# The first pair of batch tiles gathers the rows of the one-hot table instead of picking them by matrix products

## What was changed

In the first pair of tiles (tiles 0 and 1) no table is picked: both PICKED tables are gathered, so that each of the two tiles has 27 gathers. The one-hot matrices and the picks of pair 0 are gone; those of the later pairs stay where they were. Table 2 is loaded behind all weights and split into halves in the second tile; b2, w3 and table 7 are loaded once the second tile's chunk 1 is transposed. The ids of the first picks are loaded by ScalarE.

```diff
--- before.py
+++ after.py
@@ -21,13 +21,14 @@
 TILES = BATCH // P
 
 
+
 PICKED = [7, 2]
 SECOND = [2, 4, 6, 7]
-GATHERED = [f for f in range(FEATURES) if f not in PICKED] + PICKED[:1]
-ORDER = GATHERED + PICKED[1:]
+GATHERED = [f for f in range(FEATURES) if f not in PICKED] + PICKED
+ORDER = GATHERED
 GATHERS = len(GATHERED)
 PICKED_AT = FEATURES - len(PICKED)
-SIZES = [4, 4, 4, 4, 4, 4, 2]
+SIZES = [4, 4, 4, 4, 4, 4, 3]
 CHUNK = max(SIZES)
 CHUNKS = [list(range(sum(SIZES[:q]), sum(SIZES[:q + 1]))) for q in range(len(SIZES))]
 assert sum(SIZES) == GATHERS
@@ -59,7 +60,6 @@
 SIDE = PICKED_AT - 1
 SIDE_BUFFERS = 2
 SIDE_IDS_AT_ONCE = 16
-TABLE_AFTER = 7
 W_AHEAD = 4
 
 PIECES = 4
@@ -116,6 +116,8 @@
 
 def picked_in(pair):
 
+    if pair == 0:
+        return []
     return [0, 1] if pair in SECOND else [1]
 
 
@@ -126,12 +128,9 @@
 
 def hots_in(tile, q):
 
-    if tile.t == 0:
-        pair, slots = 0, [2, 3, 4, 4]
-    elif tile.parity == 1 and tile.t + 1 < TILES:
-        pair, slots = tile.pair + 1, [1, 2, 4, 5]
-    else:
+    if tile.parity == 0 or tile.t + 1 == TILES:
         return []
+    pair, slots = tile.pair + 1, [1, 2, 4, 5]
     tables = picked_in(pair)
 
     blocks = [(k, part) for k in tables for part in range(TABLE_HOTS)]
@@ -141,12 +140,12 @@
 
 def picks_taken_after(tile, q):
 
-    return tile.parity == 0 and q == (NQ - 1 if tile.t == 0 else 1)
+    return tile.parity == 0 and tile.pair >= 1 and q == 1
 
 
 def rows_of(t, q):
 
-    return [f for f in CHUNKS[q] if not (f >= PICKED_AT and t // 2 in SECOND)]
+    return [f for f in CHUNKS[q] if f - PICKED_AT not in picked_in(t // 2)]
 
 
 def gathers_of(t, q):
@@ -292,9 +291,6 @@
                              weights[j].rearrange("(c p) n -> p c n", c=PIECES)
                              ).then_inc(w_loaded[j], 16)
 
-            def load_first_pick_ids():
-                sp.dma_start(pick_ids_sb[1][:, :], pick_ids[1, 0].partition_broadcast(P)).then_inc(pick_ids_loaded[1], 16)
-
             def load_table(k):
                 sp.dma_start(table_raw[k][:, :, :], picked_tables[k].rearrange("p (b d) -> p b d", b=ROW_BLOCKS)
                              ).then_inc(table_loaded[k], 16)
@@ -303,12 +299,7 @@
             sp.dma_start(ids_sb[:, GATHERS:], ids[:, GATHERS:]).then_inc(ids_loaded, 16)
             for j in range(W_PAIRS):
                 load_weights(j)
-                if j == TABLE_AFTER:
-                    load_first_pick_ids()
-                    load_table(1)
-            sp.dma_start(b2_sb[:, :], b2.partition_broadcast(P)).then_inc(small_loaded, 16)
-            sp.dma_start(w3_sb[:, :], w3.partition_broadcast(P)).then_inc(small_loaded, 16)
-
+            load_table(1)
             sp.dma_start(dense_sb[:, :], dense[:, :]).then_inc(dense_loaded, 16)
 
             def fetch_side_rows(i):
@@ -323,6 +314,10 @@
                         sp.dma_start(side_rows[i % SIDE_BUFFERS][at + p:at + p + 1, :], tables[SIDE][bass.ds(row, 1), :]
                                      ).then_inc(side_loaded[i], 16)
 
+
+            sp.wait_ge(transposed, tile_of(1).chunks(1))
+            sp.dma_start(b2_sb[:, :], b2.partition_broadcast(P)).then_inc(small_loaded, 16)
+            sp.dma_start(w3_sb[:, :], w3.partition_broadcast(P)).then_inc(small_loaded, 16)
             load_table(0)
             sp.dma_start(side_ids_sb[:, :], side_ids[:, :]).then_inc(side_ids_loaded, 16)
             sp.wait_ge(side_ids_loaded, 16)
@@ -376,8 +371,9 @@
                 nc.scalar.copy(w_hi[:, 2 * j:2 * j + 2, :], w_raw[:, 2 * j:2 * j + 2, :]).then_inc(w_hi_ready, 1)
 
             def load_pick_ids(pair, k):
-
-                act.wait_ge(hot_ready, hots_before(pair) * HOT_BLOCKS)
+                if pair >= 2:
+
+                    act.wait_ge(hot_ready, hots_before(pair) * HOT_BLOCKS)
                 act.dma_start(pick_ids_sb[k][:, :], pick_ids[k, pair].partition_broadcast(P)
                               ).then_inc(pick_ids_loaded[k], 16)
 
@@ -387,10 +383,10 @@
 
             def pick_halves_hi(pair):
 
-                act.wait_ge(pick_raw_ready, 2 * pair + 1)
-                if pair >= 1:
-
-                    act.wait_ge(pick_multiplied, 2 * pair)
+                act.wait_ge(pick_raw_ready, 2 * pair - 1)
+                if pair >= 2:
+
+                    act.wait_ge(pick_multiplied, 2 * pair - 2)
                 part = slice(picked_in(pair)[0] * PAIR, len(PICKED) * PAIR)
                 nc.scalar.copy(pick_hi[:, part], picks[:, part]).then_inc(pick_hi_ready, 1)
 
@@ -453,8 +449,8 @@
                     if n == 0:
                         for j in weights_after(q):
                             split_weights(j)
-                        if q == 2:
-                            split_table(1)
+                    if n == 1 and q == 0:
+                        split_table(1)
                     for j in late_weights_after(n, q):
                         split_weights(j)
                     if n == 2 and q == 3:
@@ -505,7 +501,7 @@
                                             None, ALU.is_equal).then_inc(hot_ready, 1)
 
             def pick_halves_lo(pair):
-                dve.wait_ge(pick_hi_ready, pair + 1)
+                dve.wait_ge(pick_hi_ready, pair)
                 part = slice(picked_in(pair)[0] * PAIR, len(PICKED) * PAIR)
                 nc.vector.tensor_tensor(pick_lo[:, part], picks[:, part], pick_hi[:, part].bitcast(F32),
                                         ALU.subtract).then_inc(pick_lo_ready, 1)
@@ -614,7 +610,7 @@
                     if prev is not None and q == 4:
                         extras_lo(prev, n)
                     embedding_raw(tile, q)
-                    if q == 0 and tile.parity == 1 or picks_taken_after(tile, q):
+                    if q == 0 and tile.parity == 1 and tile.pair >= 1 or picks_taken_after(tile, q):
                         pick_raw(tile)
                     if picks_taken_after(tile, q):
                         pick_halves_lo(tile.pair)
@@ -633,13 +629,9 @@
                         make_hot(pair, k, part, count)
                 q = NQ - 1
                 embedding_raw(tile, q)
-                if picks_taken_after(tile, q):
-                    pick_raw(tile)
                 if prev is not None and not last_tile:
                     h1_lo(prev, n)
                 embedding_lo(tile, q)
-                if picks_taken_after(tile, q):
-                    pick_halves_lo(tile.pair)
                 if n == 0:
                     for j in weights_after(q):
                         split_weights(j)
@@ -676,10 +668,10 @@
 
                 if part == 0:
                     pe.wait_ge(table_lo_ready[k], 1)
-                    if pair >= 1 and k == picked_in(pair)[0]:
-
-                        pe.wait_ge(pick_lo_ready, pair)
-                        pe.wait_ge(pick_raw_ready, 2 * pair)
+                    if pair >= 2 and k == picked_in(pair)[0]:
+
+                        pe.wait_ge(pick_lo_ready, pair - 1)
+                        pe.wait_ge(pick_raw_ready, 2 * pair - 2)
                 pe.wait_ge(hot_ready, (count + 1) * HOT_BLOCKS)
                 into = picks[:, k * PAIR:(k + 1) * PAIR]
                 for b in range(HOT_BLOCKS):
@@ -690,9 +682,7 @@
                 last.then_inc(hot_used, 1)
 
             def multiply_picks(tile):
-                if tile.t == 0:
-                    pe.wait_ge(w_lo_ready, FEATURES)
-                pe.wait_ge(pick_lo_ready, tile.pair + 1)
+                pe.wait_ge(pick_lo_ready, tile.pair)
                 for k in picked_in(tile.pair):
                     part = slice(k * PAIR + tile.parity * P, k * PAIR + (tile.parity + 1) * P)
                     block = PICKED_AT + k
@@ -724,7 +714,8 @@
             def products(tile, burst):
                 if burst == 0:
                     pe.wait_ge(raw_ready, tile.chunks(NQ - 1))
-                    pe.wait_ge(pick_raw_ready, tile.t + 1)
+                    if tile.pair >= 1:
+                        pe.wait_ge(pick_raw_ready, tile.t - 1)
                     if tile.t == 0:
 
                         pe.wait_ge(w_lo_ready, 2 * LATE - 4)
@@ -821,11 +812,9 @@
                     transpose_rows(tile, 1)
                 for q in range(NQ - 2 if n < TILES - 1 else NQ - 4):
                     multiply_rows(tile, q)
-                    hots = hots_in(tile, q)
                     if n == 0 and q == NQ - 3:
-
                         transpose_rows(tile, NQ - 2)
-                    for pair, k, part, count in hots:
+                    for pair, k, part, count in hots_in(tile, q):
                         pick_rows(pair, k, part, count)
                     if prev is not None:
                         if q == 0:
@@ -852,7 +841,8 @@
                 products(tile, 0)
                 transpose_rows(following, 0)
                 multiply_rows(tile, NQ - 1)
-                multiply_picks(tile)
+                if tile.pair >= 1:
+                    multiply_picks(tile)
```

## The program it belongs to

```python
e = jnp.stack([tbl_0[ids[:, 0]], ..., tbl_26[ids[:, 26]]], axis=1)      # 2048 x 27 x 128
interactions = jnp.einsum('bfd,bgd->bfg', e, e)[:, TRIU_I, TRIU_J]      # 351 per sample
h = jnp.concatenate([e.reshape(2048, -1), interactions, dense_ctx], axis=1)   # 2048 x 3823
h = jnp.maximum(h @ W_top1 + b_top1, 0.0)                               # W_top1 3823 x 512
h = jnp.maximum(h @ W_top2 + b_top2, 0.0)                               # W_top2 512 x 256
y = h @ W_top3
```

## Baseline

| what | value |
|---|---|
| median of three runs | 536.5 us |
| the profiled execution | 536.86 us |
| its span in the profile | 535.1 us |
| mean granted TensorE clock | 0.994 of full |
| TensorE matmul (PE) busy | 508.0 us, 95% |
| GpSimd (POOL) busy | 382.7 us, 72% |
| VectorE (DVE) busy | 263.1 us, 49% |
| gathers issued (line 358) | 401 |

### Its profile

The page is one execution under the profiler, slowest core; times in us unless marked ns, Lnnn a source line. Parts: engine busy times, 40 slices in busy tenths (PEclk is TensorE's granted clock), DMA queues, the critical chain, the costliest instruction groups (busy, mean ns, idle before and its releaser), DMA issues.

```text
span 535.1 us, 17293 instructions
## 1 busy us (share of the span) xinstructions
PE 508.0 (95%) x6440; PEld 415.5 (78%) x6440; DVE 263.1 (49%) x524; ACT 120.7 (23%) x215; POOL 382.7 (72%) x408
## 2 busy tenths in 40 slices
PE   0689999999999999999999999999999999999996
PEld 0577887778878788788887888788887888888874
DVE  2777635536354453536545452634636265354523
ACT  4974312211112111111211111121112112111111
POOL 6777777777777777777777777777777777777600
PEclk9979999999999999999999999999999999999999
DMA  8787232122222213222221223222232222222200
GB/s 269 242 254 201 55 74 57 52 53 57 67 55 55 58 51 77 57 56 54 61 64 52 57 57 71 57 57 54 57 74 56 56 58 51 57 57 55 54 2 2
DMA packets 26050, 39.50 MB, mean 74 GB/s; under 512 B 8151, under 2 KB 19294, under 8 KB 25966
## 3 DMA queue, kind: packets, MB, share of 16 engines
q0 software_dynamic: 12832, 26.31, 18.9%
q1 hardware_dynamic: 11550, 10.65, 6.5%
q10 hardware_dynamic: 1584, 1.44, 1.5%
HBM read 38.36 MB, written 0.01 MB: 72 GB/s over the span
## 4 chain that ended last, share of the span: by engine, by line
PE 66%; POOL 21%; issue 7%; DMA 3%; ACT 1%; DVE 1%; ACTq 0%; POOLq 0%; DVEq 0%
POOL rows L358 21%; PE acc L669 15%; PE acc L673 15%; PE acc L670 15%; PE trans L665 7%; PE gram L738 7%; DMA rows<-table,ids_sb 2%; PE picks L687 1%; PE picks L688 1%; PE misc L776 1%; PE misc L669 1%; PE misc L673 1%; PE misc L670 1%; PE misc L754 1%; DVE w_lo L484 0%
## 5 line engine op out<-in xcount | busy, mean ns | idle before, releaser
L358 POOL DMA_INDIRECT rows<-table,ids_sb x401 | 381.9, 952 | 123.2 <-issue 119.8
L669 PE MATMUL acc<-w_hi,emb_hi 128*128 128x512 f32 x408 | 172.8, 424 | 0.0
L673 PE MATMUL acc<-w_hi,emb_lo 128*128 128x512 f32 x408 | 162.9, 399 | 0.0
L670 PE MATMUL acc<-w_lo,emb_hi 128*128 128x512 f32 x408 | 162.4, 398 | 0.0
L542 DVE TENSOR_TENSOR emb_lo<-trans,emb_hi 128x512 fp32r<-128x512 f32 (+2 forms) x112 | 71.8, 641 | 182.2 <-ACT emb_hi L408 182.0
L408 ACT CAST emb_hi<-trans 128x512 fp32r<-128x512 f32 (+2 forms) x112 | 61.5, 550 | 336.3 <-PE trans L665 328.0
L673 PEld LDWEIGHTS acc<-w_hi,emb_lo 128*128 128x128 f32 x408 | 77.6, 190 | 19.3
L670 PEld LDWEIGHTS acc<-w_lo,emb_hi 128*128 128x128 f32 x408 | 78.1, 191 | 13.7
L669 PEld LDWEIGHTS acc<-w_hi,emb_hi 128*128 128x128 f32 x408 | 78.0, 191 | 13.7
L665 PE MATMUL trans<-ident,rows 128*128 128x128 f32 x401 | 66.4, 286 | 20.0 <-DMA rows<-table,ids_sb 19.5
L533 DVE COPY embT<-trans 128x512 f32<-128x512 f32 (+2 forms) x112 | 72.6, 649 | 10.1 <-PE trans L665 10.1
(11 more groups left out here) (63 smaller groups left out, 349.2 us busy)
## 6 DMA issues: line engine op xcount, KB each, us to landing
side_rows<-table SPq DMA_DIRECT2D x896, 0.5 KB
w_raw<-weights SPq DMA_DIRECT2D x16, 512.0 KB, 5.4
rows<-table,ids_sb POOLq DMA_INDIRECT x401, 2.5
pick_ids_sb<-pick_ids ACTq DMA_DIRECT2D x11, 128.0 KB, 3.7
table_raw<-picked SPq DMA_DIRECT2D x2, 512.0 KB, 6.9
ids_sb<-ids SPq DMA_DIRECT2D x1, 195.0 KB, 2.5
pick_ids_sb<-pick_ids SPq DMA_DIRECT2D x1, 128.0 KB
b_sb<-b SPq DMA_DIRECT2D x1, 128.0 KB, 5.2
```

What stands on the lines that cost most here:

```text
L358: nc.gpsimd.indirect_dma_start(rows[:, f, :], None, tables[f], bass.IndirectOffsetOnAxis(ap=ids_sb[:, tile.t * GATHERS + f:tile.t * GATHER ...
L669: nc.tensor.matmul(into, hi, weight_hi, start=first, stop=False)
L670: nc.tensor.matmul(into, hi, weight_lo, start=False, stop=False)
L673: return nc.tensor.matmul(into, lo, weight_hi, start=False, stop=final)
```

## Forecast, written ahead of the run

The prediction took GpSimd's unbroken row of gathers to bound the kernel, with saved TensorE work lost in waits: 536.5 us plus two gathers at 1.25 us, 2.5 us, gives 539.0 us, 8 times in 10 between 537.4 and 540.4 us.

## On the chip

The kernel needs nearly the same time, 0.33% more.

The changed kernel took 538.46 us (median of 11 runs, 538.02 to 539.73), the kernel before 536.57 us beside it (11 runs, 535.35 to 538.03). The ratio is 1.0033, with a 95% interval from 1.0021 to 1.0045, or 1.1 to 2.4 us slower on 536.57 us. The change made the kernel slower by a third of a per cent.

What follows compares the result with a forecast made beforehand.

Steps and rivals of the forecast that it cites:

- The row of gathers sets the pace though TensorE is busy for 95% of the time: 3 to about 504 us: GpSimd starts a gather every 1.25 us, 401 in all, setting TensorE's pace.
- The saved TensorE work only lengthens its waits: First tile: 1.9 us of picks go, about 0.2 us of transposes come; this only lengthens waits in tiles 1 and 2.
- the 1.7 us that the prediction had worked out from the picks: First tile: 16 picks at 0.12 us, 1.9 us, against two more transposes, about 0.2 us.
- The later loads of the table, b2 and w3 are absorbed by 129 us: Second tile: ScalarE or VectorE held up a few us, absorbed by 3 us old waits, 1.7 saved, 2.5 later gathers.
- Two gathers at 1.25 us put off the wait at 129 us by 2.5 us, the one at 286 us too, and the end with it: Two gathers added ahead of TensorE's waits at 95, 129 and 286 us; end moves 2.5 us to 539.0 us.
- the term of 2 x 1.25 us: Two added gathers at 1.25 us from start to start on GpSimd: 2.5 us more.
- a doubt: Single gathers that took 0.7 to 0.9 us more than the rest could fall away or be added.
- The strongest way to the other side: Waits of 0.5 to 1 us come from slow landings; TensorE's work binds, 534.8 us; faster by over 0.3%: 0.06.
- The rival: The strongest way to the other side: slow landings (3.45 us), not the row of gathers, cause TensorE's waits; 534.8 us.

## Review

### Why the prediction was right, and where its size was off

The main cause of the slowdown is that the change puts two more gathers into GpSimd's unbroken row of gathers, early in a kernel in which TensorE catches up with that row again and again; each puts off the start of all that follow by about 1.25 us. Two runs show it from both sides. The changed kernel with just two gathers of the second tile left out took 536.37 us, beside 536.25 us for the kernel before (ratio 0.9998, 0.9987 to 1.0008), and the kernel before with just two idle gathers added took 539.81 us (ratio 1.006, 1.004 to 1.008). The change itself measured 538.46 us against 536.57 us.

- *The row of gathers sets the pace though TensorE is busy for 95% of the time: right.* GpSimd shows as 72% busy only because each gather is 0.94 us of work and a gap of 0.30 us, in which the profile names nothing that it waited for. Between 3 and 506 us no gap is longer than 0.32 us. By the Trainium skill, page "DMA: Bandwidth & Descriptors", section "SWDGE vs HWDGE vs iDMA", a core in GpSimd computes the descriptors of such a transfer in software; the trace agrees in that a gather keeps GpSimd busy for 0.94 us or more, while its rows land 2.5 us (median) after its issue.

- *The saved TensorE work only lengthens its waits: right.* PE's busy time fell by 3.1 us (508.0 to 504.9) and the span grew by 1.9 us (535.1 to 537.0). The weight loads' waits for rows from 60 us on grew from 3.5 to 6.7 us. TensorE was 2.6 us ahead of the kernel before at its fifth group of transposes (31.84 against 34.44 us), 0.3 us ahead at 63.26 us and 2.2 us behind at 97.42 us. More came off than the 1.7 us that the prediction had worked out from the picks (16 of them at 0.12 us, less two transposes): the first tile also waited less for rows and ran less at the lower clock. The fourth group of transposes started at 27.17 us instead of 28.14 us, behind 2.4 us without a matmul instead of 3.6 us, and from 30 to 35 us the granted clock was 0.88 of full instead of 0.61. Of the lead of 2.6 us only about 0.5 us are picks (four of them lay ahead of the fifth group), 1.0 us is the earlier landing, and the rest, 1.1 us, is an estimate of what the clock gave. By 97 us it was gone, in waits for rows.

- *The later loads of the table, b2 and w3 are absorbed by 129 us: right.* With the loads put back and the gathers kept, the kernel took 539.31 us (ratio 1.0055, 1.0037 to 1.0074). That isn't less than with the change (1.0021 to 1.0045), so the later loads didn't cause the slowdown. They can slow single landings: in the changed kernel with eight gathers fewer, rows took 4.60 us to land at 51 us beside them, where the median is 2.5 us. By 97 us TensorE was waiting for the row of gathers all the same.

- *Two gathers at 1.25 us put off the wait at 129 us by 2.5 us, the one at 286 us too, and the end with it: the mechanism was right, the term of 2 x 1.25 us too large.* At 129 us the transposes came 2.0 us later, and the end 1.9 us by both the spans and the medians; 2.5 us lies just above the interval of 1.1 to 2.4 us. A count of gathers times their usual distance leaves out the single long ones. The gather at 28 us had taken 1.65 us before and took 0.94 us after, 0.7 us less, and one at 67 us took 1.38 us, 0.4 us more. With smaller ones the last gather started 2.2 us later in these two profiles, not 2.5. The timelines tell where the long ones come from: the gather at 28 us started while VectorE took the low half of table 2 (27.59 to 28.81 us) and ended 0.82 us after it. The change moved that operation to 47.97 to 49.19 us, where the gathers started at its very edges (47.93 and 49.18 us) and none was long; the one at 67 us started while VectorE took the low halves of the last weights, and ended 0.82 us after that (67.53 us). The place at 48 us is luck: in two other profiles with the operation near there a gather was long. The prediction had named such gathers as a doubt, with 0.7 to 0.9 us each, but had left them out of its sum. The last wait for rows also wasn't at 286 us any more but at 381.5 us, where the gather waited for came about 2.0 us later than its counterpart; the work behind it is unchanged, so this is the delay that reaches the end. That work isn't TensorE's alone, as the prediction had it: behind 513 us pieces of VectorE and ScalarE stand on the chain too, the longest 1.96 us.

- *The strongest way to the other side, slow landings and TensorE's own work binding, with 534.8 us: didn't come.* In the changed kernel the waits at 131, 193.5 and 381.5 us stood behind landings of 2.50, 2.48 and 2.58 us, ordinary ones. The rival had a point in the kernel before: its wait of 0.48 us at 286 us stood behind a landing of 3.45 us, and would have been none behind a median one. With eight gathers of the second tile left out the changed kernel took 533.35 us, and the kernel before with six left out 534.0 us (ratios to the kernel before 0.9932, 0.9905 to 0.9959, and 0.9942, 0.9922 to 0.9962). In both no wait for rows was left from 60 us on. So TensorE's own work would allow some 3 us less, once the row of gathers is shorter. What the picks of the first pair are worth then (1.7 us, as worked out from their rows) wasn't shown: the two kernels differ in the place of the loads too, and the one without picks lost its lead of 1.7 us in a wait of 2.15 us beside those loads.

### What to carry to other kernels

An engine with small, evenly spaced gaps can set the pace at 72% busy, as GpSimd does here. Look at the distance from start to start and at whether it is ever longer than that, and multiply the distance by the number of instructions that a change adds ahead of the last place where the busy engine waits for it. Then look for the longer ones and for what runs beside them, for a change may move that too: here the count gave 2.5 us and the kernel lost 1.9. Work taken off the engine that looks full was worth nothing ahead of such a place; with six gathers taken off the row the kernel before took 3.0 us less.

### What the runs showed beyond that

The long gathers stand beside work of VectorE, and not beside a load. In all seven profiled kernels VectorE takes the low halves of the two picked tables, each in one operation of 1.2 us. Within 13 of these 14 operations a gather started, 0.3 us or more before its end, and each of the 13 gathers ended 0.81 or 0.82 us after the operation, whether it took 1.16 or 2.00 us. The 14th is the one of the changed kernel at 48 us, with a gather's start 0.04 us before it and the next 0.01 us before its end; there no gather was long. So the length of such a gather is what is left of the operation at its start, plus 0.8 us. Where table 2 is loaded behind the eighth of the 16 weight loads (the kernel before, the same with two idle gathers, the same without six gathers, and the changed kernel with the loads put back), the operation runs near 28 us and so does the long gather, of 1.65 to 2.00 us; where it is loaded behind all weights, the operation runs at 48 to 50 us, and a gather there took 1.16 us with two gathers left out and 1.67 us with eight left out. The one for table 7 comes at 95 to 99 us in all seven, more than 40 us after that table's load was issued, with a gather of 1.29 to 1.84 us beside it. So it is the operation and not the load that the long gather goes with. No run moved the operation alone.
